# The last attention of a four-layer audio tower, rewritten as three stages with scores in both orientations

## The chip, the cores and the metric

The kernel runs on one core of a Trainium2 chip, all in 32-bit floats. The metric is the device time of one execution in microseconds (us); lower is better. Inside the core, TensorE (PE, with its weight loads shown apart as PEld), VectorE (DVE), ScalarE (ACT), GpSimd (POOL) and SyncE (SP, which starts the DMAs) run their own instruction lists and wait for each other by semaphores. TensorE's clock is granted at one of two levels, 1.2 GHz (shown as 0.5) and 2.4 GHz (shown as 1.0).

## The reference

Sixteen sequences of 250 tokens of width 128 pass through four layers, each an attention and a feed-forward network, with a layer norm before each. The change is in the last attention (`_L3_ffn_ref`, 8 heads of 16 columns; in this kernel it works on the 16 sequences of 250 tokens):

```
b, s, d = x.shape
q = (x @ Wq + bq).reshape(b, s, H, HD)
k = (x @ Wk + bk).reshape(b, s, H, HD)
v = (x @ Wv + bv).reshape(b, s, H, HD)
scores = jnp.einsum('bqhd,bkhd->bhqk', q, k) / jnp.sqrt(jnp.float32(HD))
attn = jax.nn.softmax(scores, axis=-1)
o = jnp.einsum('bhqk,bkhd->bqhd', attn, v).reshape(b, s, d) @ Wo + bo
h = _layernorm(x + o, ln1_g, ln1_b)
...
```

`x` is the layer-normed `h`. What follows (the norm, a gate, eight experts) is not changed.

## The kernel before, in words

The program is a row of stages, each a block that all engines enter and leave together; within a stage each engine's list is written by hand, in the order in which it runs. `h` (and here a second copy, `x8`) lies in SBUF as 32 tiles of 125 tokens; a sequence ("batch", `b`) is two tiles.

The last attention is `stage_plain_attention` with the prefix `a4`. It shares the class `Attention` with the attentions `a1` and `a3`, so lines of that class stand in the trace for all three; the profile leaves out digits in names, and `a_pS` in a stretch after 7228 us is `a4_pS0` or `a4_pS1`. Queries and keys are kept transposed, 16 rows per head, each head at its own quarter of the partitions (`head_rows`: rows 32 i to 32 i + 15, with i the head modulo 4). For each of the 128 (batch, head) pairs:

- TensorE: the scores, tokens by keys, in `pe_scores` (L836, 2 calls with 250 columns into `pS`); a turn of the exponentials of the head before (`pe_turn`, L854, 4 transposes into `pE`); and their product with the values of the head before that (`pe_weigh`, L875, 4 calls with 16 columns into `pY`).
- VectorE: one row maximum, negated (L1024).
- ScalarE: two exponentials with the maximum as bias and the row sum as a second result (L956, each with a readout of the sum), and one copy of the turned exponentials (L942).

Once a batch, between the heads, come the transposes of the input (L1274), the projections (L1281, L1283), the division by the sums (L997), the turn of the result (L888), the output projection (L894) and the sum into `x8` (L208, L1349, L1351). A call of `matmul` on 32-bit data stands in the trace as two MATMUL records, called passes here; a transpose as one. The experts' matmuls (L705, L715) and the scan of layer two (L1921, two matmuls of 64 rows each at the lower and the upper half of the partitions, by turns) are met below for their durations; other stages aren't touched.

Of the kernel before, what the change touches and what calls it, by code (L numbers as in the profile page):

```python
# [15 lines left out]
ALU = mybir.AluOpType  # L16
ACT = mybir.ActivationFunctionType
X = mybir.AxisListType.X

B, L, D = 16, 250, 128  # L20
P = 125
TB = L // P
NT = B * TB
# [8 lines left out]
class Chain:  # L32


    def __init__(self, eng, sem, at=0, held=None):
        self.eng, self.sem, self.at, self.n, self.held = eng, sem, at, 0, held
# [55 lines left out]
def rows(ap, n=P):  # L92

    return ap.partition_broadcast(n)
# [294 lines left out]
def bank_rows(ps, n=D):  # L389

    return ps[0:P, 0:TB * n].rearrange("p (t o) -> p t o", t=TB)
# [378 lines left out]
H, HD, HG = 8, 16, 4  # L770


def halves(ps):

    return ps[0:P, 0:TB * L].rearrange("p (t n) -> p t n", t=TB)
# [577 lines left out]
                a.dve(dve, 1 if residual is None else 2, feed, queries, values, add)  # L1353


def stage_affine_norm(core, name, x, g_dram, b_dram):

    nc = core.nc
    with ExitStack() as ctx:
        s = Stage(core, ctx, name)  # L1360
        g, be = s.sb("g", [P, D]), s.sb("b", [P, D])
        g_in, chain = s.sem("g_in"), s.sem("chain")
        with nc.Block() as block:
            @block.sync
            def _(sp):
                sp.dma_start(g[:], rows(g_dram)).then_inc(g_in, 16)
                sp.dma_start(be[:], rows(b_dram)).then_inc(g_in, 16)

            @block.vector
            def _(dve):  # L1370
                step = Chain(dve, chain)
                for t in range(NT):
                    last = nc.vector.tensor_scalar(x[:, t, :], x[:, t, :], core.mean[:, t:t + 1], core.rstd[:, t:t + 1],
                                                   ALU.subtract, ALU.mult)
                step(last)
                dve.wait_ge(g_in, 32)
                step(nc.vector.tensor_tensor(x[:], x[:], g[:].unsqueeze(1).to_broadcast([P, NT, D]), ALU.mult))
                step(nc.vector.tensor_tensor(x[:], x[:], be[:].unsqueeze(1).to_broadcast([P, NT, D]), ALU.add))
# [1153 lines left out]
def build(nc, d, out):  # L2532

    with ExitStack() as ctx:
        core = Core(nc, ctx)
# [29 lines left out]
        stage_stats(core, "s8")  # L2565
        with ExitStack() as own:
            x8 = Stage(core, own, "x8").sb("x", [P, NT, D])
            stage_plain_attention(core, "a4", d["a4_wq"], d["a4_wk"], d["L3_ffn_Wv"], d["L3_ffn_Wo"], d["a4_bq"],
                                  d["a4_bk"], d["L3_ffn_bv"], d["L3_ffn_bo"], residual=x8)
            stage_stats(core, "s8b", src=x8)  # L2570
            stage_affine_norm(core, "n8", x8, d["L3_ffn_ln1_g"], d["L3_ffn_ln1_b"])
            ff = FeedForward(core, own, "f3")
            stage_gate_logits(core, ff, d["L3_ffn_gate_W"], d["L3_ffn_gate_b"], 8, src=x8)
            stage_argmax_weights(core, ff)
            stage_experts(core, ff, d["L3_ffn_W1"], d["f3_b1"], d["L3_ffn_W2"], d["L3_ffn_b2"], ACT.Gelu_apprx_tanh)
# [12 lines left out]
def spread_heads(w):  # L2588

    out = np.zeros((w.shape[0], 2, 4, 32), w.dtype)  # L2590
    out[:, :, :, 0:16] = w.reshape(w.shape[0], 2, 4, 16)
    return out.reshape(w.shape[0], 2, 128)


def layout(ins):

    T = {k: np.asarray(v) for k, v in ins.items()}
# [15 lines left out]
    for n in "qk":  # L2613
        T["a4_w" + n] = spread_heads(T.pop("L3_ffn_W" + n))
        T["a4_b" + n] = spread_heads(T.pop("L3_ffn_b" + n)[None]).transpose(2, 1, 0)[:, :, 0]
    return T


# [13 lines left out]
```

## Time and profile before

| what | value |
|---|---|
| time, median of 2 runs | 8443.37 us (8436.48 to 8450.26) |
| span of the profiled execution, first to last instruction | 8424.4 us |
| time outside the span, by the two runs | 12 to 26 us |
| TensorE busy | 7547.6 us, 90% of the span |
| mean granted clock of TensorE | 0.799 |
| the last attention, from the end of its statistics to the next stage | 7228.6 to 7862.8 us: 634.2 us, clock 0.56 |

The span is read as the sum of the stages, since they don't overlap. The profile doesn't give the time of the profiled execution apart from its span; it lies 12 to 26 us above it if it ran as the two runs did. "Idle" at the end of a row is the time for which the engine had nothing before the instruction, with what ended it.

### The profile page before, as it was taken

The numbers are of one execution on the slowest core, as the hardware profiler recorded it, in microseconds if no ns is written. First come the engines' busy times: TensorE is split into PE (matmuls) and PEld (weight loads), VectorE is DVE, ScalarE is ACT, GpSimd is POOL, SyncE is SP. The second block draws the span as 40 slices with busy tenths as digits, with TensorE's granted clock in tenths as the row PEclk, the third lists the DMA queues.
The fourth block names the chain that finished last, engine by engine and source line by source line (L and its number), as shares of the span: only waits on it lengthen the run. The fifth ranks groups of instructions, "written<-read, shape, count | busy, mean of one in ns | idle before, by whom it ended". The sixth has DMA issues, their size and how long they took to land. (4 is left out here: it accounts for less than half of the span.)

```text
span 8424.4 us, 123172 instructions
## 1 busy us (share of the span) xinstructions
PE 7547.6 (90%) x44844; PEld 6201.4 (74%) x44844; DVE 3341.2 (40%) x8404; ACT 2632.6 (31%) x5811; POOL 1009.7 (12%) x992
## 2 busy tenths in 40 slices
PE   6498899998699999999999999978599899899698
PEld 5376677776588888888888888856477688788576
DVE  5412322223455555555555555544511333222211
ACT  1133222222233333333333333233233333333233
POOL 0000000000422223332222222100000000000000
PEclk5699555555799999999999999989799655555699
DMA  1000000000000000000000000011100000000000
GB/s 32 20 0 1 0 0 0 0 0 0 4 1 1 1 1 1 1 1 1 1 1 1 1 1 1 1 43 75 47 0 0 3 0 0 3 0 0 21 0 10
DMA packets 39516, 58.96 MB, mean 7 GB/s; under 512 B 4701, under 2 KB 31479, under 8 KB 39159
## 3 DMA queue, kind: packets, MB, share of 16 engines
q1 hardware_dynamic: 39159, 53.98, 1.9%
q8 instruction: 250, 4.10, 0.2%
q14 instruction: 107, 0.88, 0.0%
HBM read 51.93 MB, written 2.05 MB: 6 GB/s over the span
## 5 line engine op out<-in xcount | busy, mean ns | idle before, releaser
L1950 PE MATMUL d_pM<-d_wv,d_bmT 125*125 125x64 f32 x7168 | 914.2, 287 | 81.5 <-DVE d_wv L2292 78.1
L1950 PEld LDWEIGHTS d_pM<-d_wv,d_bmT 125*125 125x125 f32 x7168 | 881.9, 203 | 128.8 <-DVE d_wv L2292 102.6
L836 PE MATMUL a_pS<-a_kT,a_qT 16*125 16x250 f32 x1536 | 725.3, 620 | 50.7 <-DVE a_qT L1207 48.7
L1890 PE MATMUL d_pB<-d_bmT,d_bm 125*123 125x123 f32 (+3 forms) x6144 | 708.1, 258 | 0.3
L2110 ACT ACTIVATE d_bm<-d_pA 125x492 f32<-125x492 f32 (+4 forms) x640 | 349.5, 546 | 1044.9 <-PE d_pA L1895 1044.9
L1895 PE MATMUL d_pA<-d_bm,d_bmT 125*125 125x123 f32 (+3 forms) x5120 | 667.0, 274 | 0.0
L2298 DVE TENSOR_TENSOR d_wv<-d_wv,d_pM 125x256 f32<-125x256 f32 x896 | 371.6, 420 | 686.2 <-PE d_pM L1950 684.6
L875 PEld LDWEIGHTS a_pY<-a_v,a_probT 125*125 125x125 f32 x3072 | 640.0, 309 | 0.0
L1890 PEld LDWEIGHTS d_pB<-d_bmT,d_bm 125*123 125x123 f32 (+3 forms) x6144 | 628.1, 172 | 14.5 <-issue 0.7
L875 PE MATMUL a_pY<-a_v,a_probT 125*125 125x16 f32 x3072 | 626.0, 342 | 0.0
L1895 PEld LDWEIGHTS d_pA<-d_bm,d_bmT 125*125 125x125 f32 x5120 | 614.0, 190 | 0.0
L2280 DVE COPY d_bmT<-d_pB 123x492 f32<-123x492 f32 (+5 forms) x768 | 444.9, 586 | 357.5 <-PE d_pB L1890 357.3
L836 PEld LDWEIGHTS a_pS<-a_kT,a_qT 16*125 16x125 f32 x1536 | 410.3, 295 | 147.8 <-issue 68.5
L1024 DVE TENSOR_REDUCE a_neg_max<-a_pS 125x2 f32<-125x500 f32 x256 | 173.6, 678 | 854.9 <-PE a_pS L836 854.0
L956 ACT ACTIVATE a_prob<-a_pS,a_neg_max 125x250 f32<-125x250 f32 x512 | 235.2, 465 | 806.6 <-DVE a_neg_max L1024 806.6
L854 PEld LDWEIGHTS a_pE<-ident,a_prob 125*125 125x125 f32 x1536 | 329.7, 301 | 203.8 <-issue 180.8
L854 PE MATMUL a_pE<-ident,a_prob 125*125 125x125 f32 x1536 | 422.7, 425 | 13.5 <-ACT a_probT L942 9.1
L2163 POOL TENSOR_TENSOR d_sq<-d_qk 125x1024 f32<-125x1024 f32 x64 | 121.2, 1893 | 1968.5 <-ACT d_v L2068 1968.5
L2103 ACT ACTIVATE d_bm<-d_pC 125x500 f32<-125x500 f32 x128 | 75.1, 587 | 846.0 <-PE d_pC L1930 846.0
L868 PEld LDWEIGHTS a_pZ<-a_vc,a_col_prob 125*125 125x125 f32 x1024 | 225.3, 327 | 70.4 <-issue 70.4
L844 PE MATMUL a_pC<-a_qT,a_kT 16*125 16x250 f32 x512 | 259.0, 657 | 1.1 <-ACT a_col_prob L969 1.1
L742 ACT ACTIVATE f3e_hid<-f3e_pH,f3e_b 128x500 f32<-128x500 f32 x256 | 173.3, 677 | 270.8 <-PE f3e_pH L715 269.7
(505 smaller groups left out, 12347.4 us busy)
## 6 DMA issues: line engine op xcount, KB each, us to landing
a_kT<-in_L_attn_k SPq DMA_DIRECT2D x16, 900.0 KB, 4.6
a_vT<-in_L_attn_v SPq DMA_DIRECT2D x16, 900.0 KB, 6.4
tok_xT<-in_xT SPq DMA_DIRECT2D x16, 375.0 KB, 6.8
f0e_w<-in_L_ffn_w SPq DMA_DIRECT2D x1, 2048.0 KB
f0e_w<-in_L_ffn_w SPq DMA_DIRECT2D x8, 256.0 KB
f2e_w<-in_L_ffn_w SPq DMA_DIRECT2D x1, 2048.0 KB
f2e_w<-in_L_ffn_w SPq DMA_DIRECT2D x8, 256.0 KB
f3e_w<-in_L_ffn_W SPq DMA_DIRECT2D x1, 2048.0 KB
```

Source lines behind the costliest of these rows:

```text
L836: mm = nc.tensor.matmul(halves(self.pS[h % 2])[:, t, :], self.qT[r, g, t * P:(t + 1) * P], self.kT[r, g, :], start=True, stop=True)
L844: mm = nc.tensor.matmul(halves(self.pC)[:, t, :], self.kT[r, g, t * P:(t + 1) * P], self.qT[r, g, :], start=True, stop=True)
L854: mm = nc.tensor.transpose(halves(self.pE)[:, k, q * P:(q + 1) * P], self.prob[h % 2][:, q, k * P:(k + 1) * P], self.core.ident[0:P, 0:P])
L868: mm = nc.tensor.matmul(self.pZ[0:P, q * D + h * HD:q * D + (h + 1) * HD], self.col_prob[h % 2][:, k, q * P:(q + 1) * P], self.vc[h % 2][: ...
L875: mm = nc.tensor.matmul(self.pY[0:P, q * D + h * HD:q * D + (h + 1) * HD], self.probT[h % 2][:, k, q * P:(q + 1) * P], self.v[:, k, h * HD ...
L956: nc.scalar.activation(self.prob[h % 2][:, t, :], src, ACT.Exp, bias=self.neg_max[:, h, t:t + 1], scale=1.0, accum_out=self.sum[:, h, t:t ...
L1890: mm = nc.tensor.matmul(turned4(pB[g])[0:rest, h, P - rest:], bm[g][lv % 2][:, h, 0:rest], bmT[g][lv][:, h, P - rest:], start=True, stop=True)
L1895: mm = nc.tensor.matmul(turned4(pA[g])[:, h, 0:rest], bmT[g][lv][:, h, :], bm[g][lv % 2][:, h, 0:rest], start=True, stop=True)
L1950: mm = nc.tensor.matmul(wide4(pM[g])[:, h, :], bmT[g][lv][:, h, :], wv[g][:, h, :], start=True, stop=True)
L2110: nc.scalar.activation(bm[g][(lv + 1) % 2][:, :, 0:rest], turned4(pA[g])[:, :, 0:rest], ACT.Copy).then_inc(S["a_ready"], 1)
L2280: nc.vector.tensor_copy(bmT[g][lv + 1][0:rest, :, P - rest:], turned4(pB[g])[0:rest, :, P - rest:]).then_inc(S["b_ready"], 1)
L2298: nc.vector.tensor_tensor(wv[g][:], wv[g][:], wide4(pM[g]), ALU.subtract if lv == 0 else ALU.add).then_inc(S["w_ready"], 1)
```

## The change

`stage_plain_attention` is called for `a3` alone; `a4` becomes `stage_head_attention`, three stages one after the other, all written out without loops on the engines:

1. `stage_project_heads` (prefix `a4p`): all projections, two batches a turn. x goes in place into `x8`, the values get 32 columns per head (16 values, a one, 15 zeros).
2. `stage_weigh_heads` (`a4w`): 32 groups G of four heads of one batch. The scores are made twice: tokens by keys (L1534, into `pS`) for the maxima alone, and keys by tokens (L1554, into `pE`) from 17 rows: the 17th row of the keys is one (`mark_ones` in their bias), that of the queries the negated maximum (turned by two transposes, L1543, and added by VectorE, L1621). The exponentials (one per head, no bias, no sum) so come out already turned, and the product with the values (L1565) has the 32 columns of values as weights, 250 columns moving, and one quarter of the output partitions for each of the four heads. Row 17 of each result is the sum.
3. `stage_join_heads` (`a4j`): the results are turned back, divided, turned, projected and added.

```diff
+GROUPS = 2 * B
+SCORE_ORDER = (2, 3, 0, 1)
...
+def stage_project_heads(core, name, tiles, x, wq, wk, wv, bq, bk, bv):
...
+            @block.gpsimd
+            def _(pool):
+                nc.gpsimd.memset(tiles.v[:], 0.0).then_inc(zeroed, 1)
+                pool.wait_ge(zeroed, 1)
+                nc.gpsimd.memset(tiles.v[:, :, :, HD:HD + 1], 1.0).then_inc(v_clear, 1)
...
+                def project(i):
+                    pe.wait_ge(xT_ready, i + 1)
+                    for g in range(2):
+                        if i:
+                            pe.wait_ge(q_kept, 2 * (i - 1) + g + 1)
+                        nc.tensor.matmul(pQ[g][:, 0:WIDE], w["q"][:, g, :], xT[i % 2][:], start=True, stop=True
+                                         ).then_inc(q_there, 1)
...
+                pe.wait_ge(w_ready, 2)
+                turn(0)
+                for i in range(TURNS):
+                    if i + 1 < TURNS:
+                        turn(i + 1)
+                    project(i)
...
+                for i in range(TURNS):
+                    if i + 1 < TURNS:
+                        feed(i + 1)
+                    for g in range(2):
+                        dve.wait_ge(q_there, 2 * i + g + 1)
...
+                    dve.wait_ge(v_there, i + 1)
...
+def stage_weigh_heads(core, name, tiles, add_bias=None):
...
+        pS, pE = [s.ps(f"pS{j}") for j in range(4)], [s.ps(f"pE{j}") for j in range(2)]
+        pY, pN = s.ps("pY"), s.ps("pN")
...
+                def scores(G, k):
+                    i, at = SCORE_ORDER[k], 4 * G + k
+                    if at >= 4:
+                        pe.wait_ge(max_ready, at - 3)
+                    r = head_quarter(i, HD)
+                    for t in range(TB):
+                        mm = nc.tensor.matmul(halves(pS[i])[:, t, :], tiles.queries(G)[r, t * P:(t + 1) * P], tiles.keys(G)[r, :],
+                                              start=True, stop=True)
+                    mm.then_inc(s_there, 1)
+
+                def turn_maxima(G):
+                    pe.wait_ge(max_ready, 4 * G + 4)
+                    if G:
+                        pe.wait_ge(qa_ready, G)
+                    for t in range(TB):
+                        mm = nc.tensor.transpose(pN[:, t * P:(t + 1) * P], neg[G % 2][:, t, :], core.ident[0:P, 0:P])
+                    mm.then_inc(neg_there, 1)
+
+                def shifted(G, i):
+                    n = 4 * G + i
+                    if i == 0:
+                        pe.wait_ge(qa_ready, G + 1)
+                    if n >= 2:
+                        pe.wait_ge(e_ready, n - 1)
+                    r = head_quarter(i, HD + 1)
+                    for k in range(TB):
+                        mm = nc.tensor.matmul(halves(pE[n % 2])[:, k, :], tiles.keys(G)[r, k * P:(k + 1) * P], qa[G % 2][r, :],
+                                              start=True, stop=True)
+                    mm.then_inc(t_there, 1)
+
+                def weigh(G):
+                    b, g = G // 2, G % 2
+                    pe.wait_ge(e_ready, 4 * G + 4)
+                    if g == 0 and b:
+                        pe.wait_ge(y_kept, b)
+                    for k in range(TB):
+                        for i in range(4):
+                            mm = nc.tensor.matmul(pY[head_quarter(i), g * L:(g + 1) * L], tiles.v[:, TB * b + k, 4 * g + i, :],
+                                                  e[(4 * G + i) % 8][:, k, :], start=k == 0, stop=k == TB - 1)
+                    mm.then_inc(y_there, 1)
...
+                for G in range(GROUPS):
+                    for i in range(4):
+                        shifted(G, i)
+                        if G + 1 < GROUPS:
+                            scores(G + 1, i)
+                        if i == 1 and G:
+                            weigh(G - 1)
+                    if G + 1 < GROUPS:
+                        turn_maxima(G + 1)
+                weigh(GROUPS - 1)
...
+                        nc.scalar.activation(e[n % 8][:], halves(pE[n % 2]), ACT.Exp).then_inc(e_ready, 1)
...
+                for G in range(1, GROUPS):
+                    maxima(G)
+                    shift(G)
...
+def stage_join_heads(core, name, tiles, wo, into):
...
+                for b in range(B):
+                    turn(b)
+                    if b + 2 < B:
+                        to_tokens(b + 2)
+                    if b:
+                        output(b - 1)
+                output(B - 1)
...
+                weigh(0)
+                for b in range(1, B):
+                    weigh(b)
+                    if b >= 2:
+                        add(b - 2)
+                add(B - 2)
+                add(B - 1)
...
-            stage_plain_attention(core, "a4", d["a4_wq"], d["a4_wk"], d["L3_ffn_Wv"], d["L3_ffn_Wo"], d["a4_bq"],
-                                  d["a4_bk"], d["L3_ffn_bv"], d["L3_ffn_bo"], residual=x8)
+            stage_head_attention(core, "a4", d["a4_wq"], d["a4_wk"], d["L3_ffn_Wv"], d["L3_ffn_Wo"], d["a4_bq"],
+                                 d["a4_bk"], d["L3_ffn_bv"], d["L3_ffn_bo"], into=x8)
...
+    T["a4_bk"] = mark_ones(T["a4_bk"])
```

TensorE before, three heads in the middle of a batch (each row one or more calls; `x2` is two calls):

```order
L836 MATMUL a4_pS0<-a4_kT,a4_qT 125x250 x2
L854 MATMUL a4_pE<-ident,a4_prob1 125x125 x4
L875 MATMUL a4_pY<-a4_v,a4_probT0 125x16 x4
L836 MATMUL a4_pS1<-a4_kT,a4_qT 125x250 x2
L854 MATMUL a4_pE<-ident,a4_prob0 125x125 x4
L875 MATMUL a4_pY<-a4_v,a4_probT1 125x16 x4
```

TensorE after, one group in the middle of `a4w` (the eight `pY` calls go through `e0` to `e3` twice, one head per quarter of the output):

```order
L1554 MATMUL a4w_pE0<-a4w_qa1,a4_kT 125x250 x2
L1534 MATMUL a4w_pS2<-a4_kT,a4_qT 125x250 x2
L1554 MATMUL a4w_pE1<-a4w_qa1,a4_kT 125x250 x2
L1534 MATMUL a4w_pS3<-a4_kT,a4_qT 125x250 x2
L1565 MATMUL a4w_pY<-a4w_e0,a4_v 32x250
L1565 MATMUL a4w_pY<-a4w_e1,a4_v 32x250
L1565 MATMUL a4w_pY<-a4w_e2,a4_v 32x250
L1565 MATMUL a4w_pY<-a4w_e3,a4_v 32x250
L1565 MATMUL a4w_pY<-a4w_e0,a4_v 32x250
```

The rest of the eight products follows there, and behind it, on TensorE, the second half of the same group:

```order
L1554 MATMUL a4w_pE0<-a4w_qa1,a4_kT 125x250 x2
L1534 MATMUL a4w_pS0<-a4_kT,a4_qT 125x250 x2
L1554 MATMUL a4w_pE1<-a4w_qa1,a4_kT 125x250 x2
L1534 MATMUL a4w_pS1<-a4_kT,a4_qT 125x250 x2
L1543 MATMUL a4w_pN<-ident,a4w_neg0 128x125 x2
```

Where a head's scores stood between transposes and 16-column products, four pairs of calls on four different quarters of the partitions now stand side by side, twice a group, with the eight products of the group before between them and two transposes at the end.

VectorE after, one group:

```order
L1614 TENSOR_REDUCE a4w_neg1<-a4w_pS2 125x2
L1614 TENSOR_REDUCE a4w_neg1<-a4w_pS3 125x2
L1614 TENSOR_REDUCE a4w_neg1<-a4w_pS0 125x2
L1614 TENSOR_REDUCE a4w_neg1<-a4w_pS1 125x2
L1621 TENSOR_TENSOR a4w_qa1<-a4_qT,a4w_pN 128x250
```

The four maxima of the next group stand ahead of the sum (L1621) for which that group's first `pE` call waits.

## Rows read from the trace of the kernel before

**Rows 1.** The page: span, TensorE's busy time, granted clock in 40 slices.
```profile
span 8424.4 us, 123172 instructions
...
PE 7547.6 (90%) x44844; PEld 6201.4 (74%) x44844; DVE 3341.2 (40%) x8404; ACT 2632.6 (31%) x5811; POOL 1009.7 (12%) x992
...
PEclk5699555555799999999999999989799655555699
```
**Rows 2.** Busy time of each engine and granted clock (PEclk) in stretches of `a4`.
```profile
7228.60:7238.00 9.40, 0.00 (x0) 0.00 (x0) 1.02 (x5) 1.28 (x1) 0.00 (x0) 0.50 0.21 56
...
7244.20:7858.00 613.80, 611.92 (x2348) 497.67 (x2348) 143.03 (x310) 212.89 (x700) 0.00 (x0) 0.56 0.00 0
7273.40:7276.60 3.20, 3.20 (x9) 2.60 (x9) 0.68 (x1) 1.01 (x4) 0.00 (x0) 0.50 0.00 0
7276.60:7283.40 6.80, 6.80 (x50) 5.94 (x48) 2.38 (x5) 3.38 (x11) 0.00 (x0) 1.00 0.00 0
7283.40:7310.00 26.60, 26.60 (x93) 21.21 (x92) 6.08 (x14) 8.98 (x30) 0.00 (x0) 0.50 0.00 1
7228.60:7862.80 634.20, 618.41 (x2368) 502.35 (x2368) 146.94 (x323) 215.79 (x706) 0.00 (x0) 0.56 0.00 1
```
**Rows 3.** Instruction groups of 7244.2 to 7858 us: busy us, mean ns; idle before, releaser.
```profile
L836 PE MATMUL a_pS<-a_kT,a_qT 16*125 16x250 f32 x512 | 234.1, 604 | 1.0 <-DVE a_qT L1334 1.0
...
L1024 DVE TENSOR_REDUCE a_neg_max<-a_pS 125x2 f32<-125x500 f32 x128 | 86.8, 679 | 387.2 <-PE a_pS L836 387.2
L942 ACT ACTIVATE a_probT<-a_pE 125x500 f32<-125x500 f32 x128 | 74.8, 585 | 1.8 <-PE a_pE L854 1.8
```
**Rows 4.** Timeline of one head at clock 0.5: start us, duration us, engine, line.
```profile
7254.78 0.92 PEld L854 LDWEIGHTS a_pE<-ident,a_prob 125*125 125x125 f32 x4 [0.63 <-issue]
7254.79 1.20 PE L854 MATMUL a_pE<-ident,a_prob 125*125 125x125 f32 x4
7254.89 0.68 DVE L1024 TENSOR_REDUCE a_neg_max<-a_pS 125x2 f32<-125x500 f32 x1 [3.91 <-PE a_pS L836]
...
7255.78 1.70 PE L875 MATMUL a_pY<-a_v,a_probT 125*125 125x16 f32 x8
...
7257.42 2.02 PE L836 MATMUL a_pS<-a_kT,a_qT 16*125 16x250 f32 x4
...
7259.37 0.57 PE L854 MATMUL a_pE<-ident,a_prob 125*125 125x125 f32 x1
```
**Rows 5.** Timeline of one head at clock 1.0.
```profile
7278.52 1.10 PE L836 MATMUL a_pS<-a_kT,a_qT 16*125 16x250 f32 x4
7279.55 0.51 PEld L854 LDWEIGHTS a_pE<-ident,a_prob 125*125 125x125 f32 x4 [0.32 <-issue]
7279.55 0.70 PE L854 MATMUL a_pE<-ident,a_prob 125*125 125x125 f32 x4
```
**Rows 6.** Timeline of TensorE in the scan of layer two, L1921, clock 1.0.
```profile
2206.97 0.47 PE L1921 MATMUL d_pA<-d_kqT 64*125 64x250 f32 x1 [1.64 <-ACT d_kqT L2099]
2206.97 0.47 PE L1921 MATMUL d_pB<-d_kqT 64*125 64x250 f32 x1
2207.28 0.37 PE L1921 MATMUL d_pA<-d_kqT 64*125 64x250 f32 x1
2207.29 0.37 PE L1921 MATMUL d_pB<-d_kqT 64*125 64x250 f32 x1
2207.49 0.37 PE L1921 MATMUL d_pA<-d_kqT 64*125 64x250 f32 x1
```
**Rows 7.** Timeline of the start and the end of `a4`.
```profile
7237.34 0.60 DVE L208 TENSOR_SCALAR a_xn<-h,ln_mean,ln_rstd 125x128 f32<-125x128 f32 x2
7238.06 0.29 PEld L1274 LDWEIGHTS a_pX<-ident,a_xn 125*128 125x128 f32 x2 [19.73 <-DVE a_bq L1312]
...
7858.55 0.68 PE L888 MATMUL a_pP<-ident,a_y 125*128 125x125 f32 x2 [0.64 <-DVE a_y L997]
```
**Rows 8.** Groups of the whole trace, and of 7300 to 7862 us, for single prices.
```profile
L705 PE MATMUL f3e_pY<-f3e_w,f3e_hid 128*125 128x128 f32 x2048 | 233.6, 273 | 0.0
L715 PE MATMUL f3e_pH<-f_xT,f3e_w 128*128 x512 | 228.2, 589 | 22.9 <-DMA f3e_w<-in_L_ffn_W 22.9
...
L1340 DVE TENSOR_TENSOR a_v<-a_pX,a_bv 125x256 f32<-125x256 f32 x14 | 5.8, 414 | 0.0
L991 DVE RECIPROCAL a_inv<-a_sum 125x16 f32<-125x16 f32 x15 | 3.7, 244 | 1.1 <-ACT a_prob L956 1.1
```

More of the change, by code:

```diff
@@ L1353, in _, with __init__, queries, keys @@
                 a.dve(dve, 1 if residual is None else 2, feed, queries, values, add)
+GROUPS = 2 * B
+SCORE_ORDER = (2, 3, 0, 1)
+BATCHES_A_TURN = 2
+WIDE = BATCHES_A_TURN * L
+TILES_A_TURN = BATCHES_A_TURN * TB
+class HeadTiles:
+    def __init__(self, s):
+        self.qT, self.kT = s.sb("qT", [128, 2, B * L]), s.sb("kT", [128, 2, B * L])
+        self.v = s.sb("v", [P, NT, H, 32])
+        self.yT = self.qT
+    def queries(self, G):
+        return self.qT[:, G % 2, (G // 2) * L:(G // 2 + 1) * L]
+    def keys(self, G):
+        return self.kT[:, G % 2, (G // 2) * L:(G // 2 + 1) * L]
@@ L1356, in stage_affine_norm, with stage_head_attention @@
+def stage_head_attention(core, name, wq, wk, wv, wo, bq, bk, bv, bo, into=None):
+    with ExitStack() as own:
+        tiles = HeadTiles(Stage(core, own, name))
+        stage_project_heads(core, name + "p", tiles, into, wq, wk, wv, bq, bk, bv)
+        target = core.h if into is None else into
+        stage_weigh_heads(core, name + "w", tiles, add_bias=(target, bo))
+        stage_join_heads(core, name + "j", tiles, wo, target)
 def stage_affine_norm(core, name, x, g_dram, b_dram):
@@ L2592, in spread_heads, with mark_ones @@
     return out.reshape(w.shape[0], 2, 128)
+def mark_ones(bias):
+    out = bias.copy()
+    out[HD::32] = 1.0
+    return out
 def layout(ins):
```

207 lines of the change are left out of this document (added).

## The prediction

> **What bounds the kernel now.** I read the page first: TensorE is busy for 90% of the span, and the granted clock stands at 0.5 to 0.6 in the slices that end the run but for the last two [rows 1]. Then the stretch of the last attention: 634.2 us, TensorE busy for 618.4 of them, mean clock 0.56 [rows 2]. So the stage is TensorE's alone: the reductions on VectorE waited 387.2 us in all for scores, and ScalarE waits for TensorE too [rows 3]. One head shows what the 618 us are: 1.20 us of turns, 1.70 us of 16-column products, 2.02 us of scores, one behind the other and overlapping a little, 7254.78 to 7259.37 = 4.59 us [rows 4]; times 128 heads 587. At clock 1.0 the same scores take 1.10 and the turns 0.70 [rows 5]. That clock came only after a run of dense projections with 128 rows, and was gone 6.8 us later, in the middle of heads [rows 2]. Three things can save time, then: fewer passes per head, passes that run at the same time, and the clock.
>
> **Whether passes run at the same time** decides this case, and one place of the kernel shows it. In the scan of layer two, two matmuls on the lower and the upper 64 partitions start at one moment, 2206.97, the next two at 2207.28 and 2207.29, then 2207.49 [rows 6]. They take turns in the program by whole calls, and a call is two passes; yet the second pass of the first call starts only 0.3 us after the first pass of the second call. So a call to a part of the rows that is free doesn't wait until the call ahead of it is through. A pair costs some 0.21 us a pass at 2.4 GHz, that is 0.42 at 1.2; four passes of one quarter, with the end of the last, are the 2.02 us of scores above [rows 4]. I take it that what holds for two halves holds for four quarters, which no row shows.
>
> The Trainium skill, in "TensorE: Matmul & The Clock Gate", Part 3 (Packing small matmuls), speaks for and against this: tiles at distinct row groups run at the same time, but matmuls start and end strictly in the order of the program. By that second sentence the upper half's first pass could not have begun before the lower half's second; the trace disagrees. It is the second rival below.
>
> **The change, stage by stage.** TensorE's 618 us go; what comes instead:
>
> *Projections (a4p).* Before, the first transpose came 9.4 us after the statistics [rows 2], and the new stage starts on the same steps (weights loaded, norm): 9.4. GpSimd's clearing of the values, for which VectorE waits, lies beside the weights' DMA and is paid once at most; no row prices it, and I put it at 0, with up to another 9.4 in the range. Eight turns follow. TensorE in a turn at 2.4 GHz: Q and K are 4 calls of 500 columns, 8 passes of 228.2/512 = 0.446 (at 2.4 GHz, as long as one of 250 columns at 1.2), 3.57; values 8 passes of 233.6/2048 = 0.114, 0.91 [rows 8]; 4 transposes at half the 0.70 us per four of [rows 5] and as much again for waiting on them, 0.70 in all. 5.2 us. Besides, it stalls for VectorE: the norm of the next four tiles stands behind the addition of the values, which waits for this turn's last pass, so TensorE waits 0.68 (a wide VectorE step, [rows 3]) + four norms at 0.30 to 0.34 (0.60 the longer record of two, [rows 7]) + 0.12 to notice, 2.2. Turn 7.5, eight 60; with 9.4, 5 more for a first turn at half the clock and 1 at the end, **75 us**. The projections are what raised the clock before [rows 2], so 2.4 GHz is my choice; at 1.2 throughout it is 32 more.
>
> *Scores and weights (a4w).* Per group of four heads TensorE has three sets of four independent chains of four passes: two of scores (two calls into `pE`, two into `pS`, all on different quarters of the rows), one of products (four quarters of the output columns). At 1.2 GHz with quarters side by side each set costs what a chain costs, 2.0 us [rows 4], 6.0 together. Then a chain through VectorE that nothing covers: behind the group's last scores two row maxima, 2 x 0.68 = 1.36 [rows 4], 0.12 until TensorE sees it (VectorE's end at 7237.94, the weight load at 7238.06, [rows 7]), two transposes 0.68 [rows 7], the sum 0.41 (the nearest row is the addition of 256 columns from PSUM, 414 ns, [rows 8]) and 0.16 for the two hand-overs. **Period 8.7 us.** The same wait exists nowhere before, since scores stood two heads ahead; the maxima of the next group stand ahead of the sum on VectorE, so nothing can slip past. VectorE has 4 x 0.68 + 0.41 = 3.1 us per group and ScalarE 4 x 0.585 = 2.3 [rows 3], both below. The start (scores 2.0, the other two maxima 1.36, and the same 2.7 us chain) is about 6.1, with a barrier and the first wait for cleared tiles put at 1.5; 31 periods are 270; the last group (its `pE` calls 2.0, products of the group before 2.0, last exponential 0.6, own products 2.0, copy 0.6) 7: **285 us**. Bounds: 2.4 GHz on one side, quarters in sequence on the other (rivals). GpSimd's addition of the bias into `x8` has this whole stage to hide in.
>
> *Join (a4j).* Per sequence on TensorE at 1.2 GHz: four 250-to-token transposes and two turns, some 0.85 + 0.46 at what [rows 7] shows for two (0.68 with its end), the output 4 passes 1.2 with its start; then the reciprocal 0.24 [rows 8], the product 0.41 to 0.53 and 0.12 stand between transposes and the next turn. Period 3.4 us, 16 of them 54, and 5 to start: **59 us**; at 2.4 GHz about 42.
>
> Two more barriers between stages: 2 us. Sum 75 + 285 + 59 + 2 = 421, against 634.2: **213 us less**. The profiled execution had a span of 8424.4, 12 to 26 us below the two runs, whose median is 8443.4; a saving inside the span comes off the median alike. 8443 - 213 = **8230 us**, 2.5% less.
>
> **Rivals.**
>
> 1. *The clock rises in the weighing.* For it: in the scan, matmuls side by side on 64 rows stand at 2.4 GHz [rows 6], and the new sets are denser in columns than the old 16-column products. Against it: 0.56 in the old stage, where TensorE was never idle either [rows 2], and in each new period 2.7 us without dense work. At 2.4 GHz three sets cost 1.1 each [rows 5] instead of 2.0, a transposition 0.35 instead of 0.68: period 8.7 - 2.7 - 0.4 = 5.6. 32 x 3.1 = 99 and 17 from the join: 115 less, **8115 us**.
>
> 2. *Calls start strictly in order.* Then a quarter's chain begins only when the call ahead has begun its last pass: a set of scores takes 4 + 3 + 3 + 3 = 13 passes of 0.446 = 5.8 us, the products, whose neighbours are on different quarters, 2 + 7 = 9 passes, 4.0. Period 5.8 + 5.8 + 4.0 + 2.7 = 18.3; 32 x 9.6 = 307 more, **8540 us**. Speaks against it: the order of starts at [rows 6].
>
> 3. *Columns don't share.* No row of before shows two quarters of the output columns at work together. If they go one by one, the products are 16 passes of 0.446, 7.1 us instead of 2.0: 32 x 5.1 = 163 more, **8393 us**. The page and part named above gives 2.38 times the speed for three column tiles together: by an estimate from it the four-deep set would cost about five passes, 0.4 us a group and some 14 us more, 8244; no run here shows column tiles at work yet.
>
> 4. *No quarter shares with another, the slower side.* Rows could share in halves alone, or not among weights that lie in different tiles. Each set is then 16 passes, 7.1 us, in TensorE's order; period 21.3 + 2.7 = 24, 32 x 15.3 = 490 more: **8720 us**. It ends slower than before as soon as the period passes 15.4 us (213/32 = 6.7 above mine), and by over 2% past 20.6. What speaks against it is again [rows 6], though with halves.
>
> **How the numbers follow.** Forecast 0.50, rival 1 0.25, rival 2 0.08, rival 3 0.08, rival 4 0.05, something else 0.04. The forecast's own range is 8170 to 8290 (the join at 42 and a period of 7.3 at the low end; projections 32 more and a period of 9.6 at the high one). Rival 1 reaches down to 8080 with a period of 4.8 us in place of 5.6; up to 8400 lies rival 3. 8080 to 8400 holds the forecast, rival 1 and most of rival 3, about 0.8. A measurement of this kernel can tell about 2%, the bounds being 8274.5 and 8612: faster 0.71 (rival 1, and the forecast but for 0.04), same 0.23 (that rest, rivals 2 and 3, some of the unknown), slower 0.06 (rival 4).
>
> **What would show it.** In the new profile: the distance between two sums into `a4w_qa` (L1621), 8.7 us by my sum, 5.6 by rival 1, 18 and 24 by rivals 2 and 4, 13.8 by rival 3; starts of L1554 and L1534 on four quarters within hundredths of a microsecond; the same for four L1565; the granted clock by stretch of the three stages; the turn in a4p (7.5) and the period in a4j (3.4). I am wrong if VectorE's maxima or ScalarE's exponentials, not TensorE's sets, end each part of the period; if the list of some 100 TensorE instructions per group, written out and not looped, can't be supplied in time; or if the clock falls in the projections because of their stalls.

## The result, and the profile after

| what | before | after |
|---|---|---|
| time, median of 2 runs | 8443.37 us (8436.48 to 8450.26) | 8152.43 us (8142.35 to 8162.5) |
| ratio, 95% interval | | 0.9656 [0.9622, 0.969] |
| span of the profiled execution | 8424.4 us | 8160.6 us |
| last attention, end of its statistics to the next statistics | 634.2 us, clock 0.56 | 361.6 us, clock 0.60 |

The attention itself is 272.6 us shorter in the two profiles. The spans differ by 263.8, because the part ahead of it came out 9.5 us later in the execution profiled after (7238.1 in place of 7228.6), although its code is the same; the medians differ by 290.9, within what the two and two runs leave open (274 to 308). The 12 to 26 us that the table ahead of the prediction gives as time outside the span mix different executions: where one execution has both, time and span lie 1.9 us apart (8162.5 and 8160.6), so the one profiled before took about 8426 us, less than either of its two runs. In the four sets of seven runs that were taken later beside the experiments, the old kernel's medians are 8422 to 8436 us, so the profiles' 273 us are the better figure for the gain.

The page of the changed kernel, for [rows 1]:

```profile
span 8160.6 us, 121123 instructions
...
PE 7219.7 (88%) x44396; PEld 5870.9 (72%) x44396; DVE 3332.2 (41%) x8348; ACT 2517.6 (31%) x5291; POOL 1024.7 (13%) x1004
...
PEclk5699555555699999999999999999979965565799
```

The slices are 204 us long; the stage lies in the last 6, 5 and 7, and the 6, 5, 5 ahead of them are earlier work. Busy times and clock by stretch, for [rows 2]: the projections with their start, the weighing, the join, all three, a stretch amid the projections and one amid the weighing (columns: length, then busy time of TensorE, its weight loads, VectorE, ScalarE and GpSimd, then the granted clock, share of the DMA engines and GB/s):

```profile
7238.06:7300.70 62.64, 40.78 (x160) 23.84 (x160) 32.54 (x59) 15.54 (x25) 7.49 (x3) 0.89 0.03 7
7300.70:7576.39 275.69, 211.81 (x1600) 110.73 (x1601) 94.24 (x160) 77.28 (x145) 10.37 (x10) 0.50 0.00 1
7576.39:7599.64 23.25, 21.15 (x160) 19.20 (x160) 16.28 (x48) 6.12 (x17) 0.00 (x0) 0.93 0.01 4
7238.06:7599.64 361.58, 273.74 (x1920) 153.78 (x1920) 143.06 (x267) 98.94 (x186) 17.86 (x12) 0.60 0.01 2
7252.00:7300.00 48.00, 36.84 (x150) 21.31 (x148) 23.04 (x48) 14.36 (x22) 0.00 (x0) 1.00 0.00 1
7330.70:7450.70 120.00, 93.60 (x722) 48.74 (x720) 41.61 (x71) 33.60 (x64) 0.00 (x0) 0.50 0.00 1
```

So the three stages took 62.6, 275.7 and 23.3 us, against 75, 285 and 59 in the forecast. TensorE was busy for 97.5% of the old stage; in the weighing it is for 77%, at 1.2 GHz but for the first 2.4 us. The sum into `a4w_qa` gives the length of a group:

```profile
L1621 DVE TENSOR_TENSOR a4w_qa<-a_qT,a4w_pN x32: 416/416/417, 7305.2 to 7566.1; 128x250 f32<-128x250 f32 x32
```

(7566.1 - 7305.2) / 31 = 8.42 us, 8.45 where it has settled. One group of the timeline, for [rows 4] (start, duration):

```profile
7420.38 1.26 DVE L1614 TENSOR_REDUCE a4w_neg<-a4w_pS 125x2 f32<-125x500 f32 x2 [2.56 <-PE a4w_pS L1534]
...
7421.70 0.68 PE L1543 MATMUL a4w_pN<-ident,a4w_neg 125*128 125x125 f32 x2 [1.38 <-DVE a4w_neg L1614]
7422.41 0.42 DVE L1621 TENSOR_TENSOR a4w_qa<-a_qT,a4w_pN 128x250 f32<-128x250 f32 x1 [0.77 <-PE a4w_pN L1543]
...
7422.89 0.78 PE L1554 MATMUL a4w_pE<-a4w_qa,a_kT 17*125 17x250 f32 x1 [0.51 <-DVE a4w_qa L1621]
...
7422.90 0.78 PE L1534 MATMUL a4w_pS<-a_kT,a_qT 16*125 16x250 f32 x1
...
7422.92 0.78 PE L1554 MATMUL a4w_pE<-a4w_qa,a_kT 17*125 17x250 f32 x1
...
7422.93 0.78 PE L1534 MATMUL a4w_pS<-a_kT,a_qT 16*125 16x250 f32 x1
...
7423.46 0.62 PE L1554 MATMUL a4w_pE<-a4w_qa,a_kT 17*125 17x250 f32 x1
...
7424.88 1.89 PE L1565 MATMUL a4w_pY<-a4w_e,a_v 125*32 125x250 f32 x16
7424.94 1.07 ACT L1592 ACTIVATE a4w_e<-a4w_pE 125x500 f32<-125x500 f32 x2 [3.56 <-PE a4w_pE L1554]
```

Read it as a loop. Four calls on four quarters start within 0.04 us, and the second pass of the first (7423.46) comes after the first pass of the fourth. Sixteen product passes take 1.89 us. At the top is the wait: the last two maxima (7420.38), the transposes, the sum, and only then the next group. The list of waits says what TensorE waits for in the stage (total us, times, longest):

```profile
PE a4w_pN L1543 <- DVE a4w_neg L1614: 44.9, 32, 2.6
...
PE a4w_pE L1554 <- DVE a4w_qa L1621: 16.3, 32, 0.5
PE a4w_pY L1565 <- ACT a4w_e L1592: 1.1, 1, 1.1
```

### The profile page after: what moved, and what is told of

Its sections match the earlier page's. It is cut to its first block and busy times, and to the rows that moved or that the text cites. A ratio compares the mean times of both kernels' runs of the same rounds, so it can differ in the third digit from the quotient of the medians.

```text
span 8160.6 us, 121123 instructions
## 1 busy us (share of the span) xinstructions
PE 7219.7 (88%) x44396; PEld 5870.9 (72%) x44396; DVE 3332.2 (41%) x8348; ACT 2517.6 (31%) x5291; POOL 1024.7 (13%) x1004
## 5 line engine op out<-in xcount | busy, mean ns | idle before, releaser
L836 PE MATMUL a_pS<-a_kT,a_qT 16*125 16x250 f32 x1024 | 491.1, 629 | 49.8 <-DVE a_qT L1207 48.7
L875 PEld LDWEIGHTS a_pY<-a_v,a_probT 125*125 125x125 f32 x2048 | 437.7, 317 | 0.0
L875 PE MATMUL a_pY<-a_v,a_probT 125*125 125x16 f32 x2048 | 433.1, 350 | 0.0
L836 PEld LDWEIGHTS a_pS<-a_kT,a_qT 16*125 16x125 f32 x1024 | 277.8, 300 | 115.9 <-issue 60.3
L854 PEld LDWEIGHTS a_pE<-ident,a_prob 125*125 125x125 f32 x1024 | 223.5, 306 | 147.5 <-issue 126.5
L854 PE MATMUL a_pE<-ident,a_prob 125*125 125x125 f32 x1024 | 288.4, 433 | 11.8 <-ACT a_probT L942 9.2
L1024 DVE TENSOR_REDUCE a_neg_max<-a_pS 125x2 f32<-125x500 f32 x128 | 86.9, 679 | 467.6 <-PE a_pS L836 466.7
L956 ACT ACTIVATE a_prob<-a_pS,a_neg_max 125x250 f32<-125x250 f32 x256 | 117.8, 465 | 462.6 <-DVE a_neg_max L1024 462.6
L844 PE MATMUL a_pC<-a_qT,a_kT 16*125 16x250 f32 x512 | 259.0, 657 | 1.1 <-ACT a_col_prob L969 1.1
L742 ACT ACTIVATE f2e_hid<-f2e_pH,f2e_b 128x500 f32<-128x500 f32 x256 | 173.5, 678 | 270.7 <-PE f2e_pH L715 269.7
```

What stands on the lines that cost most here:

```text
L836: mm = nc.tensor.matmul(halves(self.pS[h % 2])[:, t, :], self.qT[r, g, t * P:(t + 1) * P], self.kT[r, g, :], start=True, stop=True)
L844: mm = nc.tensor.matmul(halves(self.pC)[:, t, :], self.kT[r, g, t * P:(t + 1) * P], self.qT[r, g, :], start=True, stop=True)
L854: mm = nc.tensor.transpose(halves(self.pE)[:, k, q * P:(q + 1) * P], self.prob[h % 2][:, q, k * P:(k + 1) * P], self.core.ident[0:P, 0:P])
L875: mm = nc.tensor.matmul(self.pY[0:P, q * D + h * HD:q * D + (h + 1) * HD], self.probT[h % 2][:, k, q * P:(q + 1) * P], self.v[:, k, h * HD ...
```

## The experiments

All are the changed kernel with an edit. Lengths are read as above: a group between two sums, the weighing from its first instruction to the join's. Runs e1, e2, e3, e5, e10, e12 and e13 were taken once, so they are read by stage in their traces; where two kernels have a stage alike it repeats closely (the weighing takes 275.7 us in the changed kernel and 275.6 in e5).

| run | group, us | weighing, us | clock amid it | attention, us |
|---|---|---|---|---|
| changed kernel | 8.45 | 275.7 | 0.50 | 361.6 |
| e1 same quarter, by turns | 14.76 | 468.6 | 0.50 | 554.7 |
| e10 same quarter, in pairs | 11.85 | 379.1 | 0.50 | 465.6 |
| e2 products by head | 8.47 | 276.4 | 0.50 | 363.5 |
| e3 one column quarter | 8.0 to 10.9 | 305.0 | 0.87 | 389.8 |
| e4 scores ahead | 7.59 | 250.9 | 0.50 | 337.2 |
| e8 e4 + halves | 6.75 | 225.0 | 0.50 | 311.2 |
| e13 four full-row calls alone | 7.4 to 10.4 | 318.1 | 0.70 | 403.2 |
| e12 e8 + full rows at the start | 6.75 | 222.9 | 0.50 | 309.6 |
| e9 e8 + four full-row calls a group | 5.92 | 200.8 | 1.00 | 285.9 |
| e11 e8 + two of them | 5.08 | 173.8 | 1.00 | 259.0 |
| e14 e11 + norm two turns ahead | 5.08 | 179.5 | 1.00 | 253.9 |

**Which calls share TensorE: e1, e10, e2, e3.**

```diff
-SCORE_ORDER = (2, 3, 0, 1)
+SCORE_ORDER = (0, 1, 2, 3)
```

> The scores for the maxima are taken in the order of heads 0, 1, 2, 3, so that each of these calls stands directly behind a call on its own quarter of the rows; the work is the same. Theory (each quarter runs its own chain, and a call that waits for its quarter doesn't hold the calls behind it): a set of scores is two chains of eight passes side by side, 8 x 0.416 = 3.3 us in place of 1.7, twice a group: the distance between two sums rises from 8.42 to about 11.8 us, the stage by about 104 us. Rival (calls start in the order of the program, so that a call that waits holds all behind it): only the last pass of one pair lies beside the first of the next, 15 passes = 6.2 us a set, distance about 17.4 us, the stage about 283 us longer. Second rival (quarters of the rows never mattered): no change.

14.76 us, neither 11.8 nor 17.4. TensorE in the first set (one call of `pE` and one of `pS` on quarter 0, then the same on quarter 1):

```profile
7500.53 2.02 PE L1554 MATMUL a4w_pE<-a4w_qa,a_kT 17*125 17x250 f32 x4 [0.51 <-DVE a4w_qa L1621]
7502.35 0.62 PE L1534 MATMUL a4w_pS<-a_kT,a_qT 16*125 16x250 f32 x1
7502.35 0.77 PE L1554 MATMUL a4w_pE<-a4w_qa,a_kT 17*125 17x250 f32 x1
7502.76 0.62 PE L1534 MATMUL a4w_pS<-a_kT,a_qT 16*125 16x250 f32 x1
...
7504.18 1.87 PE L1534 MATMUL a4w_pS<-a_kT,a_qT 16*125 16x250 f32 x4
```

Four passes alone, four beside four, four alone: 12 passes, and (14.76 - 8.45) / 2 = 3.2 us is near the price of eight more, 8 x 0.416 = 3.3. Quarter 1 was free all along, but its first call began only with the first pass of the second call on quarter 0. Both theories fell: calls do run past passes ahead of them, but not past a call that stands entirely behind a full quarter. The next run has the same `SCORE_ORDER` as e1, so each quarter keeps its eight passes, and changes the order of the calls alone:

```diff
...
-    for i in range(4):
+    for i in (0, 2):
         shifted(G, i)
+        shifted(G, i + 1)
         if G + 1 < GROUPS:
             scores(G + 1, i)
+            scores(G + 1, i + 1)
-        if i == 1 and G:
+        if i == 0 and G:
             weigh(G - 1)
```

> The scores for the maxima stand in the order of heads 0, 1, 2, 3 as in the run with calls on the same quarter (14.76 us between two sums), so each quarter has eight passes a set; but the two calls of scores keys by tokens stand side by side, and behind them the two of tokens by keys, in place of one and one by turns. Theory now (a quarter takes in only the four passes of one head; the first call that finds its quarter full holds all calls behind it, and calls already taken in run on): two heads side by side, then two more, 8 passes of 0.416 = 3.3 us a set, distance between two sums about 11.8 us, 3 us under the other order. Rival (each quarter's chain is independent of the order, and the run before was held by something else, the maxima or the exponentials): 14.8 us as there.

11.85 us, as expected: 2.9 us of each group hung on the order of calls with the same operands. That a quarter takes in just four passes is the reading that fits both runs; its size was not tried by itself.

```diff
-    for k in range(TB):
-        for i in range(4):
+    for i in range(4):
+        for k in range(TB):
```

> The eight products of a group are issued head by head (two calls on one quarter of the output columns, then two on the next) in place of round the four quarters twice; the work is the same. Theory (a call that waits for its quarter doesn't hold the calls behind it, for columns as for rows): no change, distance between two sums 8.42 us within 0.1, and four products on four quarters still start within hundredths of a microsecond. Rival (calls start in order): 4 + 3 + 3 + 3 = 13 passes of 0.416 = 5.4 us in place of 1.7, distance about 12.1 us, the stage about 117 us longer.

8.47 us, no change: with four passes a quarter, the order of the products is free. For e3 the same loop writes to one quarter:

```diff
-nc.tensor.matmul(pY[head_quarter(i), g * L:(g + 1) * L], ...
+nc.tensor.matmul(pY[head_quarter(0), g * L:(g + 1) * L], ...
```

> As the kernel with products head by head, but all four heads write their products to the first quarter of the output partitions, one over the other, so three of four heads are lost in the output; the number and size of the calls are the same, but for one call at the start of the stage that fills the other quarters once. Theory (the four quarters of the output columns run side by side and are worth a factor of four on the products): 16 passes of 0.416 one behind the other, 6.7 us in place of 1.7, distance between two sums about 13.4 us, the stage about 160 us longer than with the quarters. Rival (the products were not helped by the quarters, since the weights of 125 rows or the reading of the moving columns set their pace): no change against the kernel with products head by head.

The stage grew by 29 us only, so neither number came. The passes did fall one behind the other (nine in 3.74 us, 0.416 apart, in the first row), but the clock rose (0.87 in the second):

```profile
7420.64 3.74 PE L1565 MATMUL a4w_pY<-a4w_e,a_v 125*32 125x250 f32 x9
```
```profile
7315.82:7435.82 120.00, 94.97 (x650) 48.69 (x650) 38.81 (x67) 31.58 (x61) 0.00 (x0) 0.87 0.00 1
```

At one clock the quarters are worth 16 x 0.416 + 0.21 = 6.9 us against 1.89, 3.6 times; here the clock paid most of it back. That was the first sign of what holds the clock down.

**What the group waits for, and what sets the clock: e4, e8, e13, e12, e9, e11.** The scores a group earlier, with the first scores and the order on VectorE to match:

```diff
...
 for i in range(4):
     shifted(G, i)
-    if G + 1 < GROUPS:
-        scores(G + 1, i)
-    if i == 1 and G:
-        weigh(G - 1)
-if G + 1 < GROUPS:
-    turn_maxima(G + 1)
+    if G + 2 < GROUPS:
+        scores(G + 2, i)
+    if i == 1:
+        if G:
+            weigh(G - 1)
+        if G + 1 < GROUPS:
+            turn_maxima(G + 1)
```

> The scores for the maxima are made a whole group earlier (group G + 2 beside group G), and the two transposes of group G + 1 stand between the products and the second set of scores, so that VectorE's last two maxima and its sum lie beside TensorE's sets; the same instructions otherwise. Theory A (only the chain through VectorE goes, the clock stays at 1.2 GHz because scores use 16 or 17 rows of each quarter): distance between two sums from 8.42 to 6.7 to 6.9 us, the stage about 50 us shorter, the kernel about 0.6% faster than the changed one. Theory B (the clock was held down by the wait of 2 us in each group): TensorE is never idle now, the clock goes to 2.4 GHz, three sets of 1.1 and the turn 0.35; distance about 4.2 us, the stage about 130 us shorter, the kernel about 1.6% faster than the changed one. Rival (the chain isn't what the group waits for, but the exponentials are): no change.

What TensorE still waits for in the stage (total us, times, longest):

```profile
PE a4w_pE L1554 <- ACT a4w_e L1595: 22.6, 31, 0.8
...
PE a4w_pN L1543 <- DVE a4w_neg L1617: 2.6, 1, 2.6
```

Theory B fell: the wait for the maxima is gone, but for the first, and the clock stays at 0.50. Theory A had the direction; the group is 7.59 us, 0.7 to 0.9 more than it said, since the first set now stands directly behind the second set of the group before and waits for the exponentials that free `pE`. The kernel's ratio to before is 0.9658 [0.9642, 0.9674], not to be told from that of the change. Then `weigh(G - 1, 0)`, the four products of the first 125 keys, where `weigh` stood, and `weigh(G - 1, 1)` behind the second set:

> As the kernel with the scores made a group earlier (7.59 us between two sums), but the eight products are in two halves: the four of the first 125 keys between the two sets of scores, the four of the others behind the second set. Theory A (the group is now held by TensorE's sets and by the exponentials that free the two tiles of scores, for which the first set of a group waited 0.7 us and its second pair 0.4 more; the clock stays at 1.2 GHz): the second half of the products covers that wait, distance about 7.0 us, the stage about 20 us shorter than with the scores made earlier alone. Rival (splitting the products costs a drain each, and the wait only moves to the other set): 7.6 us or more.

6.75 us, ratio 0.9629 [0.9605, 0.9654]. The stretch of 120 us amid the weighing:

```profile
7324.48:7444.48 120.00, 120.00 (x896) 62.52 (x892) 51.95 (x89) 42.54 (x79) 0.00 (x0) 0.50 0.00 1
```

TensorE is busy for all of it by the profile, which models the ends of matmuls; by their starts, which are recorded, no two neighbouring passes lie more than 0.56 us apart. The clock is at 1.2 GHz. So neither idle time nor waits hold the clock down here. Then calls on full rows, into the part of `pY` that the group's products overwrite at once. In e13 that is the only change, with `fill(4, G)` ahead of `weigh` and eight calls behind the first set of scores. The others start from e8, with eight calls behind each of the first two sets, and they also put the two transposes of the maxima ahead of the products, which e12 shows to cost nothing (6.75 us a group, as in e8):

```diff
+def fill(n, G):
+    to = pY[:, G % 2 * L:(G % 2 + 1) * L]
+    for _ in range(n):
+        nc.tensor.matmul(to, core.ident[:], tiles.keys(G), start=True, stop=True)
```

> The changed kernel in its own order, with four calls of 128 rows and 250 columns whose result is thrown away ahead of each group's products, and eight behind the first set of scores; nothing else is changed. Theory R (the clock follows how much of the time full rows are at work, not whether TensorE waits): the clock stands at 2.4 GHz although TensorE still waits some 1.5 us in each group; the group of rival 1 of the prediction, 5.6 us, plus 8 x 0.21 = 1.7, about 7.3 us, the stage about 240 us. Theory W (both are needed, full rows and no wait): the clock is at 1.2 GHz, 8.45 + 3.3 = 11.8 us, the stage about 380 us; in between if it comes and goes.

Between the two: the groups run 7.4, 9.0, 10.4 us and again, the clock comes and goes, 0.70 in the stretch. One of the 7.41 us groups and one of the long ones:

```profile
7394.30:7401.70 7.40, 5.52 (x58) 3.56 (x58) 2.94 (x5) 2.13 (x4) 0.00 (x0) 1.00 0.01 2
7363.60:7373.92 10.32, 8.43 (x58) 5.25 (x58) 2.95 (x6) 2.61 (x5) 0.00 (x0) 0.67 0.00 0
```

Where the clock was up throughout, a group took the 7.3 us that rival 1's price gives; on the whole the calls cost 42 us more than they brought.

> As the kernel with products in halves, but four calls of 128 rows and 250 columns whose result is thrown away stand ahead of each group's products (eight of them after each of the first two sets of scores), and the two transposes stand ahead of the products; no other work is changed. Theory R (the clock is held at 1.2 GHz by the few rows at work, 16 or 17 of each quarter; full rows for longer stretches release it, as they did with products one behind the other, where the clock was 0.86 to 0.88): the clock is at 1.0 most of the time, sets take 1.0, the group about 5 us, the stage about 170 us in place of 276. Theory I (the clock is at 1.2 GHz for another reason): the calls only cost their time, 3.3 us a group, distance about 10.3 us, the stage about 330 us. Between the two, if the clock comes and goes, 6 to 9 us.

Theory R, with 0.9 us a group more than it said (5.92; I had left out that a set still waits for exponentials and that each set drains; the shares were not read apart). The kernel is at 8081.05 us (8054.55 to 8104.22), 0.9584 [0.9548, 0.9619] of before. One row of e9 and one of e11, whose edit is `fill(2, G)`:

```profile
7340.20:7460.20 120.00, 116.45 (x1181) 76.78 (x1180) 58.26 (x102) 48.50 (x92) 0.00 (x0) 1.00 0.01 1
```

> As the kernel with products in halves and thrown-away calls, but two of them in a group in place of four. Theory R, if two are enough to hold the clock: 5.92 - 4 x 0.21 = 5.1 us between two sums, the stage about 175 us. If two are too few: the clock comes and goes or falls for good, 5.1 to 8.4 us (6.75 with the two calls at half the clock), the stage up to 290 us.

```profile
7314.78:7434.78 120.00, 116.10 (x1280) 71.62 (x1279) 67.19 (x119) 55.83 (x107) 0.00 (x0) 1.00 0.01 2
```

Two are enough: 5.08 us, the weighing 173.8 us in place of 275.7, and the kernel 8045.81 us (8043.33 to 8063.49), 0.9557 [0.9534, 0.958] of before, below the interval of the change. That the calls must come in each group shows the run without them:

> As the kernel with products in halves and thrown-away calls, but without those in the groups; the eight behind each of the first two sets of scores stay. Theory R (full rows have to come again and again to hold the clock): it stands at 2.4 GHz for the first groups at most and then falls for good, since nothing in the groups raises it; 6.7 to 6.9 us between two sums for nearly all groups, the stage about 230 us. Rival (the clock once raised is held by a TensorE that never waits): about 4.3 us, the stage about 145 us.

```profile
7310.00:7330.00 20.00, 19.45 (x169) 11.95 (x168) 11.09 (x20) 6.33 (x12) 7.69 (x7) 0.78 0.00 1
7330.00:7400.00 70.00, 70.00 (x518) 36.56 (x518) 29.34 (x52) 25.42 (x49) 0.00 (x0) 0.50 0.00 1
```

The clock had been up since the projections. The groups are 6.92, 3.62, 5.92, and 6.71 to 6.75 from then on but for the last: the clock falls some 16 us into the stage and doesn't come back, TensorE busy throughout. The 3.62 us is no price of a whole group, since in this order of calls the products of group 0 come only behind it. An estimate of a group at 2.4 GHz without the calls is 5.08 - 0.84 = 4.24 us, as two calls more make the difference between e11 and e9, 5.92 - 5.08 = 0.84.

**The join and the projections: e5, e14.**

```diff
 turn(b)
+output(b)
 if b + 2 < B:
     to_tokens(b + 2)
-if b:
-    output(b - 1)
```

> In the join the output projection of a sequence stands directly behind its turn, ahead of the transposes of the sequence after next, in place of one sequence later. Theory (the join takes 23 us in place of the predicted 59 because ScalarE's copy and VectorE's division lie beside transposes and projections of other sequences, and because the clock is at 2.4 GHz): TensorE now waits for the copy once a sequence, 0.38 + 0.2 to 0.3 us, 16 times: the stage 8 to 11 us longer, the clock still 2.4 GHz. Rival 1 (the clock alone made the difference, the order hides nothing): 23 us. Rival 2 (the wait brings the clock down to 1.2 GHz): above 45 us.

34.3 us in place of 23.3, 11.0 more. Before and behind the edit, TensorE's output stands so:

```profile
7580.09 0.38 ACT L1693 ACTIVATE a4j_yT<-a4j_pT 128x250 f32<-128x250 f32 x1 [0.52 <-PE a4j_pT L1664]
...
7580.33 0.60 PE L1672 MATMUL a4j_pO<-a4j_wo,a4j_yT 128*125 128x128 f32 x4
```
```profile
7560.39 0.38 ACT L1691 ACTIVATE a4j_yT<-a4j_pT 128x250 f32<-128x250 f32 x1 [1.44 <-PE a4j_pT L1664]
...
7560.82 0.70 PE L1672 MATMUL a4j_pO<-a4j_wo,a4j_yT 128*125 128x128 f32 x4 [0.47 <-ACT a4j_yT L1691]
...
7562.64 0.70 PE L1672 MATMUL a4j_pO<-a4j_wo,a4j_yT 128*125 128x128 f32 x4 [0.47 <-ACT a4j_yT L1691]
```
```profile
7547.60:7557.60 10.00, 8.51 (x34) 7.10 (x35) 3.38 (x10) 1.14 (x3) 0.00 (x0) 0.50 0.02 7
7557.60:7581.90 24.30, 17.44 (x128) 14.22 (x127) 12.94 (x38) 4.96 (x14) 0.00 (x0) 1.00 0.00 1
```

At 2.4 GHz a sequence takes 7562.64 - 7560.82 = 1.82 us, against 1.10 and 1.42 by turns in the changed kernel, so the order accounts for about 16 x 0.56 = 9 us. The rest goes with the clock, which rose 10 us into the stage in place of 3; why it rose later was not tried.

In the projections of the changed kernel one wait of TensorE stands out:

```profile
PE a4p_pT L1419 <- DVE x_x L1471: 10.8, 6, 1.8
```

```diff
+feed(1)
 dve.wait_ge(v_clear, 1)
 for i in range(TURNS):
-    if i + 1 < TURNS:
-        feed(i + 1)
+    if i + 2 < TURNS:
+        feed(i + 2)
```

> As the kernel with products in halves and two thrown-away calls a group, and in the projections VectorE norms the tiles of a turn two turns ahead, ahead of the queries and values of the turn at hand, in place of one turn ahead and behind the values of the turn before. Theory (TensorE waits 1.8 us in six of the eight turns, 10.8 us in all, for tiles whose norm stands behind the addition of the values): the wait goes, the projections with their start take about 52 to 54 us in place of 62.6; the weighing stays at 5.08 us a group; the kernel some 9 us shorter, less than a comparison can tell. Rival (the wait moves to ScalarE's copies or to the queries that VectorE keeps): 60 us or more.

```profile
7242.72:7293.20 50.48, 39.48 (x160) 23.68 (x160) 31.61 (x58) 15.54 (x25) 7.49 (x3) 0.86 0.03 8
```

50.5 us, 12.2 less, a little more than expected. The weighing was 5.7 us longer than in e11, its clock 0.96: it fell for 3.4 us at the start (one group took 6.63 us), came back with the same two calls a group, and was down again in the last 10 us. So the two calls also raised the clock here, but did not hold it all the way through:

```profile
7307.70:7311.10 3.40, 3.40 (x16) 1.69 (x14) 1.45 (x3) 0.87 (x2) 0.00 (x0) 0.50 0.00 0
7311.10:7461.30 150.20, 145.09 (x1585) 89.89 (x1582) 81.53 (x143) 70.06 (x133) 0.00 (x0) 1.00 0.01 2
7461.30:7472.73 11.43, 10.34 (x50) 4.54 (x49) 0.00 (x0) 2.83 (x5) 0.00 (x0) 0.55 0.01 1
```

The kernel is at 8052.77 us (8042.24 to 8058.75), 0.9549 [0.953, 0.9568]: the same as e11 by time, the shortest attention by trace, 253.9 us against 634.2 before.

## Why the prediction was right, and where its sum was off

8152 lies in the range, on the side forecast; the gain was 273 us by the profile against 213 forecast. It lies below the forecast's own part of the range (8170 to 8290) and nearer to rival 1's 8115, although what rival 1 put at 99 us, the clock in the weighing, did not happen. So the total alone would point at the wrong mechanism, and that the range reached so low is owed to that rival. The stages tell them apart. Point by point:

- **Quarters side by side, at 1.2 GHz:** right. Sets take 1.8 to 2.1 us, with starts 0.01 to 0.02 us apart; the group is 8.45 us against 8.7 (the two maxima are 1.26 in place of 1.36).
- **The chain through VectorE that nothing covers:** right, 1.4 us ahead of the transposes and 0.5 ahead of the set. The run with the scores ahead (e4) took it away, and 0.86 us a group came back, 25 us; a part became a wait for exponentials, which the halves (e8) covered, 26 us more.
- **The join:** the step that was mis-sized, 59 us for 23.3, over half of what the gain exceeds the forecast by. I added the reciprocal, the product and the hand-overs to TensorE's own work, 0.8 to 0.9 us a sequence and some 13 in all, where the order of calls hides them: transposes of the sequence after next and the output of the one before lie between. TensorE waited for the product once in the whole stage:

```profile
PE a4j_pT L1664 <- DVE a4j_y L1704: 0.5, 1, 0.5
```

That is most of the 19 us by which my own figure for 2.4 GHz, 42, was too long. The series run shows by another wait, ScalarE's copy, which my sum did not have, what the order of calls is worth here: some 9 us. The other 17 us, from 59 to 42, are the clock, which I put at 1.2 GHz: it reached 2.4 some 3 us into the join, whose transposes and projections use all 128 rows.
- **The projections:** 62.6 for 75. Turns take (7295.29 - 7250.05) / 7 = 6.5 us (starts of the first and the last turn's queries) for 7.5: a 500-column pass is 0.42 and not 0.446 (starts 7258.06, 7258.48 of the weight loads), and TensorE waited in six turns, not in eight. The wait behind the values was there as said, 1.8 us for 2.2, and e14 took it away. GpSimd's clearing, which I put at 0, seems not to have been quite hidden. While it ran, VectorE's first four norms took 7.65 us; the next four took 1.12. The DMA engines were done by 7245.7 (last row), but VectorE came to the weights only at 7247.6, so the clearing seems to have held the start back by some 2 us; no run leaves it out.

```profile
7239.98 6.92 POOL L1408 MEMSET a_v<- 125x8192 f32 x1 [660.22 <-POOLq L78]
7240.03 7.65 DVE L1471 TENSOR_SCALAR x_x<-h,ln_mean,ln_rstd 125x128 f32<-125x128 f32 x4 [1.96 <-PEq L78]
...
7247.60 0.27 DVE L1476 TENSOR_SCALAR a4p_wq<-a4p_wq 128x256 f32<-128x256 f32 x1
...
7247.98 1.12 DVE L1471 TENSOR_SCALAR x_x<-h,ln_mean,ln_rstd 125x128 f32<-125x128 f32 x4
```
```profile
7245.70:7247.60 1.90, 0.00 (x0) 0.00 (x0) 1.90 (x5) 0.00 (x0) 1.77 (x2) 0.50 0.00 0
```

- **Rival 1, the clock in the weighing:** didn't happen (0.50), but its price was right: 7.41 us with 1.7 of full-row calls (e13). Only its 17 us from the join came true.
- **Rival 2, calls in order:** false for this order of quarters, half true in e1. The page "TensorE: Matmul & The Clock Gate", Part 3 (Packing small matmuls), of the Trainium skill says that matmuls start and end in the order of the program. The trace disagrees for passes: in the changed kernel the fourth call's first pass (7422.93) starts before the first call's second (7423.46). By the reading above, e1 agrees for calls that find their quarter full.
- **Rival 3, columns don't share:** false, 1.89 us for 16 passes. Its price of 163 us was never paid, even when the columns were forced to queue (e3), because the clock rose. The same part of that page of the Trainium skill gives 2.38 times for three column tiles. Four here have 3.6, by the passes of the changed kernel and of e3 at 1.2 GHz.
- **Rival 4:** false.

## What to carry to other kernels

Small matmuls gained most here when calls on different quarters of rows or columns stand next to each other, with no more than a few passes per quarter before the next quarter's turn: the same calls cost 2.9 us more a group in the wrong order. When such packed work has made TensorE's passes short, look at the granted clock before looking for waits: a busy TensorE was at half speed here, and two useless calls on full rows per group, with the chain through VectorE covered first, brought 51 us, as much as covering that chain and the wait for exponentials had brought together. Add up the waits of a pipelined stage only after checking, in the order of calls, which of them have other work in between.

## What the runs showed of the hardware that I had not expected

- TensorE busy for 120.00 of 120 us on quarters of 16 or 17 rows, by turns with 32-column products, stood at 1.2 GHz (e8); with two calls of 128 rows a group it stood at 2.4 GHz (e11). With full rows at the start alone the clock fell some 16 us into the stage (e12). With TensorE waiting in each group, four such calls didn't hold it (0.70, e13). Two more observations at 0.50 narrow it: e1 has sets of 12 passes in line on 16 or 17 rows, and the old kernel spent 2.90 of the 4.59 us of a head on turns and 16-column products with 125 rows [rows 4]. What exactly the throttle measures stays open.
- A set of the same calls takes 12 passes in e1 and 8 in e10. The reading that fits both is that a call whose quarter is full holds back calls on free quarters behind it; other depths were not tried.
- Four times as many product passes in line cost 29 us in place of 160, as the clock rose (e3).
- While GpSimd cleared 125x8192 elements, two norms on VectorE that take 0.34 us elsewhere took 6.96 and 6.76 us and ended within 0.2 us of the clearing's end; the same in the traces of e1, e11 and e14.
